# Transposes of the probabilities inside the next unit's K projection, and a tile's quantising in two parts

## The diff under test

On TensorE the K projection of the next unit is issued in two halves of six matmuls, with the ten transposes of the probabilities between them; the special order of the first two units goes. On VectorE the first four steps of a tile's quantising go ahead of `pT_lo`, and the last two behind `rest_qk(1)`, which now follows `pT_lo`. On ScalarE `split_qk(1)` goes ahead of the centring in the early pairs.

```
-            def project_qk(i, h, b):
-                for kt in range(KT):
+            def project_qk(i, h, b, kts=range(KT)):
+                for kt in kts:
...
-                last.then_inc(qk_made, 1)
+                if kts[-1] == KT - 1:
+                    last.then_inc(qk_made, 1)
... TensorE, pair
-                    late_turn = first and k < 2
-                    if not late_turn:
-                        turn_probs(u)
                     if early and n == FFN_PAIR and k == 2:
                         pe.wait_ge(ffn_w_ready, 2)
                     if more:
                         tile = ffn_tile(n, k - 1, early, twice, last)
                         if tile is not None:
                             pe.wait_ge(half_y_done, tile + 1)
-                        project_qk(1, nh, nb)
-                    if late_turn:
-                        turn_probs(u)
+                        project_qk(1, nh, nb, range(0, KT // 2))
+                    turn_probs(u)
+                    if more:
+                        project_qk(1, nh, nb, range(KT // 2, KT))
... ScalarE, pair
+                    if more:
+                        split_qk(1, u + 1, next_head)
                     chunk = STAT_CHUNKS * n + k // 2 if early and n < FFN_PAIR and h == 1 else None
                     if chunk is not None:
                         centre(chunk, 0)
...
-                    if more:
-                        split_qk(1, u + 1, next_head)
... VectorE: quantise(tile, steps) runs the six steps named in steps
+                    if quantised is not None:
+                        quantise(quantised, range(0, 4))
                     for piece, (c0, c1) in enumerate(PT_PIECES):
                         dve.wait_ge(pT_hi_done, u * 2 + piece + 1)
                         nc.vector.tensor_tensor(pT_lo[:, c0:c1], scores_ps[:, c0:c1],
                                                 pT_hi[:, c0:c1].bitcast(F32), ALU.subtract).then_inc(pT_lo_done, 1)
+                    if more:
+                        rest_qk(1, u + 1, next_head)
                     if early:
                         beside(n, k, 0)
                     if quantised is not None:
-                        quantise(quantised)
-                    if more:
-                        rest_qk(1, u + 1, next_head)
+                        quantise(quantised, range(4, 6))
```

More of the change, by code:

```diff
@@ L914, in ffn_gate, with quantise @@
                                                ALU.add, ALU.mult).then_inc(gate_done, 1)
-            def quantise(tile):
+            def quantise(tile, steps):
                 at = (tile & (GT - 1)) * P
                 tokens = [p[:, :, ds(at, P)].bitcast(F32) for p in (xT_hi, xT_lo)]
[L920 to L930, removed]
+                for step in steps:
+                    if step > 0:
+                        dve.wait_ge(quant_step, tile * 6 + step)
+                    if step == 0:
+                        ins = nc.vector.tensor_tensor(quant_v[:], *tokens, ALU.add)
+                    if step == 1:
+                        ins = nc.vector.tensor_scalar(quant_v[:], quant_v[:], inv_xw[:, 0:1], None, ALU.mult)
+                    if step == 2:
+                        ins = nc.vector.tensor_scalar(quant_m[:].bitcast(I32), quant_v[:].bitcast(I32), EXPONENT, None, ALU.bitwise_and)
+                    if step == 3:
+                        ins = nc.vector.tensor_scalar(quant_m[:], quant_m[:], FP8_LEAST, FP8_STEP, ALU.max, ALU.mult)
+                    if step == 4:
+                        ins = nc.vector.tensor_tensor(quant_v[:], quant_v[:], quant_m[:], ALU.add)
+                    if step == 5:
+                        ins = nc.vector.tensor_tensor(xq[:], quant_v[:], quant_m[:], ALU.subtract)
+                    ins.then_inc(quant_step, 1)
             def add_out(tile, count, ready):
```

## The computation

```
xn = layernorm(x)                                  # x: 8 x 512 x 512, f32
q, k, v = xn @ W_Q + b_Q, xn @ W_K + b_K, xn @ W_V + b_V   # 16 heads of 128
attn = softmax(causal(q @ k.T / sqrt(128)))        # 512 x 512 per batch and head
s = (attn @ v) @ W_O + b_O                         # summed over heads
g = silu(fp8_quant(xn) @ fp8_quant(weight).T + bias)   # one scale for all of xn, one for weight
out = x + s * g
```

## Baseline

| what | value |
|---|---|
| median of 3 runs | 2213.22 us (2211.56 to 2215.95) |
| span of the profiled execution | 2209.5 us |
| PE busy | 2118.6 us (96%) |
| DVE busy | 1512.9 us (68%) |
| ACT busy | 1068.0 us (48%) |
| POOL busy | 433.2 us (20%) |
| DMA, mean over the span | 46 GB/s |

### One profiled run, no edit

One profiled execution on the slowest core, in us unless ns is written; L12 is line 12 of the kernel. 1 busy time (PEld: TensorE's weight loads), 2 busy tenths in 40 slices (PEclk: granted clock), 3 DMA queues, 4 the chain that ended last, 5 costly groups with the idle time before them and its releaser, 6 DMA issues.

```text
span 2209.5 us, 36137 instructions
## 1 busy us (share of the span) xinstructions
PE 2118.6 (96%) x12101; PEld 1840.4 (83%) x12101; DVE 1512.9 (68%) x3145; ACT 1068.0 (48%) x2464; POOL 433.2 (20%) x281
## 2 busy tenths in 40 slices
PE   7899999999999999999999999999999999999998
PEld 7788888888788888888888888888878888888886
DVE  6877876766766656666666666666676666666676
ACT  3555544444444454454444544544445445445443
POOL 2111101110531111111142111111125111111013
PEclk9999999999999999999999999999999999999998
DMA  5022021010320100111131110001112011100101
GB/s 153 35 81 86 21 66 39 29 38 20 120 62 28 38 20 28 38 38 35 36 102 55 38 37 29 28 19 38 38 48 76 29 38 38 38 28 30 46 0 58
DMA packets 123527, 100.84 MB, mean 46 GB/s; under 512 B 4384, under 2 KB 102736, under 8 KB 123472
## 3 DMA queue, kind: packets, MB, share of 16 engines
q1 hardware_dynamic: 118992, 85.50, 12.5%
q0 software_dynamic: 4480, 14.68, 2.0%
HBM read 91.77 MB, written 8.39 MB: 45 GB/s over the span
## 4 chain that ended last, share of the span: by engine, by line
PE 72%; DVE 15%; ACT 7%; issue 5%; DVEq 0%; DMA 0%; ACTq 0%
DVE probs L971 8%; PE q_ps L314 8%; PE q_ps L313 8%; PE q_ps L312 8%; PE scores_ps L357 7%; PE k_ps L312 5%; PE k_ps L314 5%; PE k_ps L313 5%; ACT probs L581 4%; PE o_ps L312 3%; PE o_ps L314 3%; PE o_ps L313 3%; PE z_ps L312 2%; PE z_ps L314 2%; PE z_ps L313 2%
## 5 line engine op out<-in xcount | busy, mean ns | idle before, releaser
L581 ACT ACTIVATE probs<-probs,least 128x128 f32<-128x128 f32 (+3 forms) x512 | 281.9, 552 | 205.7 <-DVE least L963 205.5
L971 DVE TENSOR_SCALAR probs<-probs,rowinv 128x128 f32<-128x128 f32 (+3 forms) x512 | 294.1, 638 | 4.6
L312 PE MATMUL q_ps<-wv_hi,xT_hi 128*128 128x256 f32 x1024 | 290.6, 284 | 2.1 <-DVE q_lo L795 1.6
L313 PE MATMUL q_ps<-wv_lo,xT_hi 128*128 128x256 f32 x1024 | 290.5, 284 | 0.0
L314 PE MATMUL q_ps<-wv_hi,xT_lo 128*128 128x256 f32 x1024 | 290.5, 284 | 0.0
L604 ACT ACTIVATE pT_hi<-scores_ps 128x512 fp32r<-128x512 f32 (+1 forms) x256 | 167.1, 653 | 233.3 <-PE scores_ps L357 233.3
L650 POOL TENSOR_TENSOR wo_lo<-raw_o,wo_hi 128x1024 fp32r<-128x1024 f32 x32 | 77.1, 2411 | 970.8 <-ACT wo_hi L517 970.8
L650 POOL TENSOR_TENSOR wqk_lo<-raw_qk,wqk_hi 128x1024 fp32r<-128x1024 f32 x64 | 153.2, 2394 | 510.9 <-ACT wqk_hi L509 510.9
L963 DVE CUSTOM_DVE_ANT_0 probs<-scores_ps,mask 128x128 f32<-128x128 f32 (+3 forms) x512 | 219.7, 484 | 6.8 <-issue 5.3
L357 PEld LDWEIGHTS scores_ps<-ident,probs 128*128 128x128 f32 x1280 | 145.2, 142 | 89.8 <-DVE probs L971 80.6
L357 PE MATMUL scores_ps<-ident,probs 128*128 128x128 f32 x1280 | 167.5, 279 | 53.2 <-DVE probs L971 53.2
(11 more groups left out here) (124 smaller groups left out, 4658.7 us busy)
## 6 DMA issues: line engine op xcount, KB each, us to landing
raw_qk<-in_L_attn_W_Q_dram SPq DMA_DIRECT2D x64, 256.0 KB, 2.9
raw_qk<-in_L_attn_W_K_dram SPq DMA_DIRECT2D x64, 256.0 KB, 3.2
raw_v<-in_L_attn_W_V_dram SPq DMA_DIRECT2D x32, 512.0 KB, 3.7
raw_o<-in_L_attn_W_O_dram SPq DMA_DIRECT2D x32, 512.0 KB, 3.4
xn<-in_L_attn_x_dram SPq DMA_DIRECT2D x8, 1024.0 KB, 7.8
xres<-in_L_attn_x_dram POOLq DMA_DIRECT2D x28, 256.0 KB, 3.3
out_dram<-xres POOLq DMA_DIRECT2D x28, 256.0 KB, 2.3
gate<-in_L_attn_x_dram SPq DMA_DIRECT2D x6, 1024.0 KB, 5.7
```

Source lines behind the costliest of these rows:

```text
L312: nc.tensor.matmul(ps, left_hi, right_hi, start=first, stop=False, skip_group_check=True)
L313: nc.tensor.matmul(ps, left_hi, right_lo, start=False, stop=False, skip_group_check=True)
L581: e = nc.scalar.activation(probs[:, cols], probs[:, cols], ACT.Exp, bias=least[:, i:i + 1], scale=-1.0, accum_out=rowsum[:, i:i + 1])
L971: ins = nc.vector.tensor_scalar(probs[:, cols], probs[:, cols], rowinv[:, i:i + 1], None, ALU.mult)
```

## Timing with the edit

The kernel now needs 2.4% less time.

The kernel after takes 2159.47 us (median of 4 runs, 2157.47 to 2162.37) against 2212.85 us before: a ratio of 0.9759, with a 95% interval of 0.9745 to 0.9774, or 53.4 us less. The forecast was 2168 us, from 2156 to 2188. The profiled execution spans 2156.7 us against 2209.5 us.

The account below looks back on a forecast made before the run. The prediction took TensorE, busy 96% of the span, as the bound. It took 45 us off 2213 us, 44 us from waits for the probabilities and at best 1 us from the FFN wait: 2168 us, range 2156 to 2188.

Parts of the forecast that it names:

- The cover of 1.40 us: Ahead of TensorE's transposes: six K matmuls, 1.40 us independent of the probabilities, remove most waits whole and shorten long ones by 1.40 us.
- The 44 us for the waits for the probabilities: Before TensorE's transposes: 44 us gained off 53.2 us of waiting for late probabilities in 61 places.
- the FFN product's wait of 14.7 us: TensorE's 6 waits for K's lower part: nearly unchanged, as the same VectorE work is needed; at best 1 us gained.
- The loss that the forecast feared: Products with V in 32 tile units: 2.15 us uncovered delay each, 69 us back against 44, giving 2238 us.
- almost every gap down to the probabilities and the FFN product: TensorE's gaps: almost all come from late probabilities (53.2 us, 61 times) or the FFN product's wait (14.7 us, 6 times).
- the 3.46 us of the normalisation: VectorE in the unit shown: normalisation stretches over 3.46 us and TensorE stands 0.75 us before the transposes.

## Afterwards

### Why the prediction was right, and where it was wrong

**The main cause.** In the kernel before, TensorE stood idle ahead of the transposes of the probabilities in 61 of the 128 units (a unit is one batch and one head) for 53.2 us in all, and the change lets it work on half of the next unit's K projection there. With the TensorE part of the change alone the kernel took 2170.15 us, 43.0 us below before, and the wait fell to 10.7 us; with the VectorE and ScalarE part alone it took 2210.69 us and the wait was 55.0 us. With the whole change but a quarter of K in place of half the kernel took 2174.34 us and the wait was 22.9 us, against 2159.47 us and 15.0 us with half. The gain grows with the work put into the gap.

**The cover of 1.40 us was right, but for two units.** The forecast read the spacing of the K matmuls, 1.40 us for six, and the mean wait of 0.87 us, and concluded that most waits vanish whole and the long ones lose 1.40 us each. In the trace of the kernel before, 51 of the 61 waits are 1.1 us or shorter and ten are over 2 us; in the kernel after 9 are left. Two of the long ones did not lose 1.40 us. In the program's second unit all of K had stood ahead of the transposes, and the change leaves half: its wait grew from 2.34 to 3.70 us. The last unit has no next K to put in: 3.47 us became 3.13 us.

**The 44 us for the waits for the probabilities came out about 4 us too small, and two errors lie behind it.** The forecast took 44 us off the 53.2 us without a sum; 1.40 us off each of the 61 waits in the trace makes 42.5 us. The listed idle time fell by less, 38.2 us. But a wait costs more than the idle time that is listed for it. These are the last output matmul and the transposes in the kernel before, in a unit whose probabilities were ready:

```profile
1420.47 0.39 PE L314 MATMUL o_ps<-wo_hi,z_lo 128*128 128x512 f32 x1
1420.70 1.25 PE L357 MATMUL scores_ps<-ident,probs 128*128 128x128 f32 x10
```

and in a unit in which they came late:

```profile
1436.34 0.39 PE L314 MATMUL o_ps<-wo_hi,z_lo 128*128 128x512 f32 x1
1437.48 1.31 PE L357 MATMUL scores_ps<-ident,probs 128*128 128x128 f32 x10 [0.75 <-DVE probs L971]
```

The transposes started 0.23 us behind the matmul in the first and 1.14 us behind it in the second, and took 1.31 us in place of 1.25 us. That is 0.97 us lost for 0.75 us listed. The list counts the matmul as busy for 0.39 us, though the next one can start 0.23 us behind it. The time of a whole pair of heads, from one tile's first step of quantising to the next pair's, shows the same: 769.51 to 835.37, 65.86 us, before, and 815.16 to 879.56, 64.40 us, after. That is 1.46 us gained for two waits that list as 0.75 and 0.34 us, so about 0.2 us more per wait. For the 52 waits that went, this is by estimate about 10 us, and 38.2 + 10 = 48 us in place of the 44. The 10 us lie within TensorE's busy time, which fell by 13.8 us without any matmul less.

**That the FFN product's wait of 14.7 us stays nearly as it was, was wrong.** It fell to 4.3 us. The argument was that the product needs the same VectorE work as before. That is true, but it left out two things. First, TensorE now comes earlier: with the TensorE part alone the wait grew to 22.8 us, and 5.8 us in 25 further gaps came with it. Second, the split of the quantising moves VectorE's work, so that part of the wait falls earlier: the products with V wait 9.0 us for the lower part of the transposed probabilities, where before they waited 1.8 us. Both together, 16.5 us before became 13.3 us after, a net 3.2 us where 1 us was allowed. Of the 32 units that quantise a tile, the six waits of before all stand in the six whose quantising took 6.7 to 7.8 us; in the other 26 it took 3.4 us. Quantising is no quicker there in the kernel after (6.0 to 8.3 us), so the gain is one of order. The value of the VectorE part is what it prevents: on top of TensorE's order it brings 10.7 us (2170.15 to 2159.47 us), by itself 2.5 us.

**The loss that the forecast feared hardly came.** It named four steps of quantising, 2.15 us ahead of the low part of the transposed probabilities in 32 units, 69 us at worst. The products with V waited 9.0 us in 8 places, and one of these, of 1.8 us, was there before. In the other units that quantise, the second half of K and the V projection stand between the transposes and the product with V, and cover it: in one of them the low part was ready at 1407.99, 0.63 us before the product with V started at 1408.62.

**What the forecast did not see.** It put almost every gap down to the probabilities and the FFN product; these are 67.9 of the 86.9 us of listed waits. A single wait of 5.2 us, against 0.7 us before, stands where the FFN weight is turned: the wait for it is now ahead of the transposes, which used to run in it. The half-speed stretches are the other thing. In the kernel before, TensorE stood idle for 2.72 us before one FFN product, from 639.67 to 642.39, and from 641.7 to 644.9 its granted clock was 0.50. This is the view of stretches (busy time and count of instructions by engine, granted clock, share of DMA, GB/s) of the kernel before:

```profile
640.00:650.00 10.00, 7.61 (x31) 5.89 (x32) 7.79 (x18) 4.33 (x12) 3.00 (x4) 0.83 0.08 28
```

and of the kernel after, at the same place of the program:

```profile
625.00:635.00 10.00, 9.20 (x46) 7.54 (x47) 8.95 (x19) 4.99 (x12) 4.02 (x4) 1.00 0.11 37
```

The mean of 0.83 is a mix of 2.4 GHz (1.00) and 1.2 GHz (0.50). In the kernel after the wait is split, 1.24 us before the product with V and 0.78 us before the FFN product, and the clock stays at 1.00. The four matmuls of the FFN tile took 1.89 us before and 1.04 us after. Over the span the mean granted clock went from 0.989 to 0.993. What is missing from 1, times the span, is 24.3 us before and 15.1 us after, so the clock gave back about 9 us at most, by this estimate. No run divides the 13.8 us of busy time between the clock and the unlisted part of the waits.

**That the total fell into the range is in part luck.** The terms above make 48 + 3.2 - 4.5 = 46.7 us, and the other listed waits another 2.4 us; the remaining 4.3 us of the 53.4 us are left to the clock, within the bound just given. The forecast of 45 us had neither the unlisted part of the waits, nor the wait for the FFN weight, nor the clock, and the last two nearly cancel.

**Why the probabilities were late at all.** The forecast took the 3.46 us of the normalisation as given. It takes 1.27 us where GpSimd is quiet. In the kernel before, and in the kernel after, it took over 3.4 us in 60 of the 128 units. With a wait added on GpSimd ahead of each of the two subtractions per pair of heads that make the lower parts of the Q and K weights (2.40 us each), so that they start behind the normalisation, and everything else as before, that was left in one unit, and the kernel took 2148.51 us, 64.7 us below before. The change under study covers a wait; this removes most of it at its source. No run has both. The Trainium skill, "SBUF — State Buffer", section "Who interferes with whom", says that VectorE and GpSimd share one pair of SBUF ports, that some VectorE instructions, `tensor_scalar` among them, can take that pair for the whole instruction, and that whoever comes second is blocked. The trace agrees: the normalisation, four `tensor_scalar`s, needs 2.19 us more (3.46 against 1.27 us) beside a GpSimd subtraction of 2.40 us. In the kernel before the fourth of them alone is long; it started 0.01 us behind GpSimd's subtraction and ended 0.28 us behind it:

```profile
1434.75 2.39 POOL L650 TENSOR_TENSOR wqk_lo<-raw_qk,wqk_hi 128x1024 fp32r<-128x1024 f32 x1 [2.83 <-ACT wqk_hi L509]
```

```profile
1434.76 2.66 DVE L971 TENSOR_SCALAR probs<-probs,rowinv 128x512 f32<-128x512 f32 x1
```

### What to carry to other kernels

Work that depends on nothing, put into a wait of the bounding engine, brought back the wait here, and about 0.2 us more for each, up to the work's own length; count the places as well as the microseconds. When the bounding engine gets ahead, look at what it meets next: here the FFN product's wait would have grown from 14.7 to 22.8 us if VectorE's order had stayed. And before a wait is covered, ask why the other engine is late: one step that takes 3.46 us in some units and 1.27 us in others was the source, and moving its neighbour on GpSimd was worth 64.7 us.

### What was not expected of the hardware

- A stall of TensorE before the transposes costs about 0.2 us beyond its listed idle time (0.97 us for 0.75 us), and short stalls are not listed at all: with a quarter of K ahead of the transposes, some started 0.45 us instead of 0.23 us behind a matmul, and lasted 1.31 us instead of 1.25 us, and show no idle time.
- GpSimd's subtraction holds up VectorE's normalisation for nearly its whole length (2.19 of 2.40 us), but the subtraction that forms Q's lower part out of PSUM took 0.75 us beside it, as it did elsewhere (0.74 us and 0.75 us).
- The overlap reaches the quantising too: in the kernel before, its first step, 0.68 us in an undisturbed unit, took 3.81 us in a unit in which GpSimd finished output tiles. The timeline of the kernel before, VectorE and GpSimd:

```profile
633.94 3.81 DVE L920 TENSOR_TENSOR quant_v<-xT_hi,xT_lo 128x512 f32 x1
```

```profile
632.97 2.41 POOL L650 TENSOR_TENSOR wqk_lo<-raw_qk,wqk_hi 128x1024 fp32r<-128x1024 f32 x1
635.32 0.56 POOL L677 DMA_DIRECT2D xres<-in_L_attn_x_dram  x1
635.89 1.30 POOL L680 TENSOR_TENSOR acc<-acc,gate 128x512 f32<-128x512 f32 x1
```

It ended at 637.75, when both of GpSimd's operations and the DMA issue between them were over (637.19). In the kernel after, at the same place of the program, the first step took 0.68 us, and the third, 0.43 us in an undisturbed unit, took 2.51 us beside GpSimd's subtraction.
